# Setup, first three slots and last two slots issued as one list per engine

## The diff under test

The four compute engines and the SyncE DMA queue each get a `prologue` list, which holds the setup and slots (0, 0) to (0, 2) interleaved, and an `epilogue` list for slots (7, 2), (7, 3) and the feed-forward part of the last unit; the slots between (3 to 29) stay as they were. Each setup step has a semaphore of its own. The clears on GpSimd are cut into pieces, those of `q_diag` are written as float32, and most stand ahead of the first layer norm. The load of `w_stage` is cut in two and `state_mask` is loaded later. `pj_nat` gets memory of its own and other scratch moves to other buffers. The scaled query and key weights are written in lane order by VectorE, so that ScalarE's copy is contiguous. The scaling of the output weights and their low part move from VectorE to GpSimd, their high part to ScalarE.

The diff, cut to its core:

```diff
@@ -200,15 +207,17 @@
 
 
         fc_nat = relu_sq[:].rearrange("p g n -> p (g n)").rearrange("p (t n) -> p t n", t=HT)
-        pj_nat = masked[:, 1].rearrange("p g n -> p (g n)").rearrange("p (t n) -> p t n", t=KT)
+        pj_nat = sb("pj_nat", [P, KT, HID])
         qk_nat = y_both[:, 0:2]
-        fc_below = k_stack[:, 1].rearrange("p g c t n -> p (g c t n)").rearrange("p (t n) -> p t n", t=HT)
-
+        fc_below = sq_l[:].rearrange("p g n -> p (g n)").rearrange("p (t n) -> p t n", t=HT)
+        fc_abs = sq_h[:].rearrange("p g n -> p (g n)").rearrange("p (t n) -> p t n", t=HT)
+        pj_abs = sq_h[:].rearrange("p g n -> p (g n)").rearrange("p (t n) -> p t n", t=KT)
...
@@ -421,30 +478,58 @@
                 load(*unit_after(b, u, 3))
                 store(*prev)
 
+            def load_weights():
+
+                sp.dma_start(shapes_sb[:], shapes).then_inc(shapes_loaded, 16)
+                w_src = w_qkvz_t.rearrange("(t p) n -> p t n", p=P)
+                sp.dma_start(w_stage[:, :, 0:2 * D], w_src[:, :, 0:2 * D]).then_inc(w_cols_loaded, 16)
+                sp.dma_start(w_stage[:, :, 2 * D:2 * D + LOGITS], w_src[:, :, 2 * D:]).then_inc(w_rest_loaded, 16)
+                load(0, 1)
+                sp.dma_start(low_rank_sb[:], low_rank).then_inc(low_rank_loaded, 16)
+                for s in range(2):
+                    lanes = shapes[:, 2 * P:3 * P].rearrange("(g s e) n -> s e g n", g=4, s=2)[s]
+                    sp.dma_start(state_mask[64 * s:64 * s + 64, 0, :], lanes).then_inc(lanes_loaded, 16)
+                sp.dma_start(wo_stage[:], wo_t.rearrange("(t p) n -> p t n", p=P)).then_inc(wo_loaded, 16)
+                load(0, 2)
+
+            def prologue():
+                turn_tokens(0, 0)
+                load(0, 3)
...
-            nc.gpsimd.memset(state_diag[:], 0.0).then_inc(zeroed, 1)
-            nc.gpsimd.memset(ones[:], 1.0).then_inc(zeroed, 1)
-            nc.gpsimd.memset(z3[:], 0.0).then_inc(zeroed, 1)
-            normalise(0, 0, 0)
-            normalise(0, 0, 1)
-            xt_low(0, 0)
-            pool.wait_ge(heads_loaded, 16 * 5)
-            nc.gpsimd.tensor_copy(state_mask[:, 1], state_mask[:, 0]).then_inc(mask_doubled, 1)
-            nc.gpsimd.memset(v_pad[:], 0.0).then_inc(zeroed, 1)
-            nc.gpsimd.memset(q_diag[:], 0.0).then_inc(zeroed, 1)
-            pool.wait_ge(setup_v, V_FC_SCALES)
-            below(fc_nat, HT, fc_scale, fc_below)
-            pool.wait_ge(setup_v, V_PJ_SCALES)
-            below(pj_nat, KT, pj_scale, pj_below)
-            pool.wait_ge(zeroed, 5)
...
+            def clear_first():
+
+                nc.gpsimd.memset(ones[:], 1.0).then_inc(ones_set, 1)
+                nc.gpsimd.memset(state_diag[:], 0.0).then_inc(state_cleared, 1)
+                nc.gpsimd.memset(z3[:], 0.0).then_inc(z3_cleared, 1)
+
+            def clear_rank():
+                nc.gpsimd.memset(rank_nat, 0.0).then_inc(rank_cleared, 1)
+
+            def clear_values(half):
+                nc.gpsimd.memset(v_pad[:, half], 0.0).then_inc(v_cleared, 1)
+
+            def clear_queries(par, half):
+
+                both = q_diag[:, par].rearrange("p g s n -> p (g s n)").bitcast(F32)
+                nc.gpsimd.memset(both[:, 1024 * half:1024 * half + 1024], 0.0).then_inc(q_cleared[par], 1)
+
...
+            def prologue():
+                clear_first()
+                clear_queries(0, 0)
+                clear_values(0)
+                clear_rank()
+                clear_queries(1, 0)
+                clear_values(1)
+                clear_queries(1, 1)
+                normalise(0, 0, 0)
+                normalise(0, 0, 1)
+                xt_low(0, 0)
+                normalise(0, 1, 0)
+                normalise(0, 1, 1)
+                clear_queries(0, 1)
+                xt_low(0, 1)
+                fc_lows(0)
+                fc_lows(1)
+                repeat_z(0, 0)
+                proj_lows(0)
+                repeat_decay(0, 0)
+                proj_lows(1)
+                normalise(0, 2, 0)
+                normalise(0, 2, 1)
+                repeat_z(0, 1)
+                double_lanes()
+                xt_low(0, 2)
...
+            def output_scaled():
+
+                pool.wait_ge(inv_proj_done, 1)
+                pool.wait_ge(wo_loaded, 16)
+                nc.gpsimd.tensor_tensor(wo_stage[:], wo_stage[:], inv_proj[:].unsqueeze(1).to_broadcast([P, KT, D]),
+                                        ALU.mult).then_inc(wo_scaled_done, 1)
+
...
+            def columns_high(w):
+
+                act.wait_ge(w_scaled_done, w + 1)
+                nc.scalar.activation(wqk[:, 0, :, w * D:(w + 1) * D], w_lane[:, w], ACT.Copy).then_inc(wqk_h_done, 1)
+
...
+            def scale_columns(w):
+
+                dve.wait_ge(w_cols_loaded, 16)
+                dve.wait_ge(head_rows_done, w + 1)
+                cols = slice(w * D, (w + 1) * D)
                 for t in range(KT):
-                    cols = w_stage[:, t, 0:2 * D]
-                    count(nc.vector.tensor_tensor(cols, cols, hid_bank[0][:], ALU.mult))
-                assert steps[0] == V_W_STAGE
+                    last = nc.vector.tensor_tensor(w_lane[:, w, t].rearrange("p (o s e g) -> p o s e g", s=2, e=HD, g=4),
+                                                   by_lane(w_stage[:, t, cols]), by_lane(row_banks[w][:, 0:D]), ALU.mult)
+                last.then_inc(w_scaled_done, 1)
...
+            def prologue():
+                clear_sums()
+                stats_of(0, 0)
+                waits_for_stats(0, 0)
+                moments_of(0, 0)
+                scalars_of(0, 0)
+                row_maxima()
+                refine_rstd(0, 0)
+                write_switch()
+                decay_columns()
+                head_powers()
+                token_maxima()
+                stats_of(0, 1)
+                scale_columns(0)
+                waits_for_stats(0, 1)
+                moments_of(0, 1)
+                write_columns()
+                scalars_of(0, 1)
+                stats_of(0, 2)
+                gate_maxima()
+                refine_rstd(0, 1)
+                scale_columns(1)
+                waits_for_stats(0, 2)
+                moments_of(0, 2)
+                group_limits()
+                scalars_of(0, 2)
+                columns_low(0)
...
+                sums_before(0, 1)
+                mask(0, 0, 0, 2)
+                mask(0, 0, 0, 3)
+                mask(0, 0, 1, 0)
+                clip_log(0, 1)
+                refine_rstd(0, 3)
+                projection_scale()
+                decay_output(0, 1)
+                z_low(0, 1)
...
+            def prologue():
+                head_sum()
+                write_sums()
+                head_rows(0)
+                head_rows(1)
+                group_sums()
+                rank_products()
+                queries_t(0, 0)
+                unscale_sum()
+                values_gates(0, 0, 0)
+                keys(0, 0)
+                rank_weights(0)
+                reach_row()
+                values_gates(0, 0, 1)
+                rank_weights(1)
+                queries_t(0, 1)
+                cumulate(0, 0)
+                fc_weights(0)
+                values_gates(0, 1, 0)
+                fc_weights(1)
+                decay_rows(0, 0)
+                values_gates(0, 1, 1)
+                fc_weights(2)
+                fc_weights(3)
+                keys(0, 1)
+                proj_weights(0)
+                proj_weights(1)
+                scores(0, 0, 0, 0)
+                hidden(0, 0, 0)
+                proj_weights(2)
+                scores(0, 0, 0, 1)
+                hidden(0, 0, 1)
+                proj_scale_row()
+                scores(0, 0, 0, 2)
+                scores(0, 0, 0, 3)
+                proj_weights(3)
+                hidden(0, 0, 2)
+                scores(0, 0, 1, 0)
+                cumulate(0, 1)
+                scores(0, 0, 1, 1)
+                hidden(0, 0, 3)
+                state_update(0, 0, 0)
+                values(0, 0, 0)
+                carried(0, 0, 0)
+                scores(0, 0, 1, 2)
+                queries_t(0, 2)
+                scores(0, 0, 1, 3)
+                projected(0, 0, 0)
+                decay_rows(0, 1)
+                state_update(0, 0, 1)
+                values(0, 0, 1)
+                carried(0, 0, 1)
+                keys(0, 2)
...
+            def epilogue():
+                hidden(7, 1, 0)
+                queries_t(7, 3)
+                scores(7, 2, 0, 0)
+                keys(7, 3)
+                scores(7, 2, 0, 1)
+                hidden(7, 1, 1)
...
```

More of the change, by code:

```diff
@@ L431, in _ @@
[L431 to L444, removed]
@@ L448, in _ @@
+            def epilogue():
+                stack_queries(7, 3)
+                turn_keys(7, 3)
+                stack_keys(7, 3)
+                store(7, 1)
+                store(7, 2)
+                store(7, 3)
+            load(0, 0)
+            load_weights()
```

(253 more changed lines are left out.)

969 lines of the change are left out of this document (630 added, 339 removed).

## The program it belongs to

```python
xn = _layernorm(x)
# attention, per head (H = 16, d = 16)
Q, K, V = xn @ Wq.T, xn @ Wk.T, xn @ Wv.T
g = clip(sigmoid(xn_heads @ gw.T), 1e-06)
Gc = exp(clip(cumsum(log(g), axis=1), -30, 30)) + 1e-06
R = silu(K @ sw.T)
S = cumsum(KV * R / Gc, axis=1) * Gc
attn = einsum('blhd,blhde->blhe', Q, S) @ Wo.T
# feed-forward: ternary weights with a scale per row, and a rank-16 path
h = bitlinear(xn, w_fc) + gate * (xn @ v.T @ fast_b.T @ u.T)
ffn = bitlinear(maximum(h, 0) ** 2, w_proj)
out = x + attn + ffn
```

## The kernel as it stood

| what | value |
|---|---|
| time of the kernel, median of three runs | 721.43 us |
| time of the profiled execution | 721.03 us |
| its span in the profile | 718.9 us |
| PE (TensorE) busy | 670.3 us, 93% |
| DVE (VectorE) busy | 497.0 us, 69% |
| ACT (ScalarE) busy | 432.1 us, 60% |
| POOL (GpSimd) busy | 367.6 us, 51% |
| share of the chain of waits by engine | PE 79%, SP queue 7%, DVE 4%, issue 4%, DMA 3%, ACT 1% |

### Profiler output for the unedited kernel

The page is one execution under the profiler, slowest core; times in us unless marked ns, Lnnn a source line. Parts: engine busy times, 40 slices in busy tenths (PEclk is TensorE's granted clock), DMA queues, the critical chain, the costliest instruction groups (busy, mean ns, idle before and its releaser), DMA issues.

```text
span 718.9 us, 22073 instructions
## 1 busy us (share of the span) xinstructions
PE 670.3 (93%) x8088; PEld 584.9 (81%) x8088; DVE 497.0 (69%) x1284; ACT 432.1 (60%) x996; POOL 367.6 (51%) x468
## 2 busy tenths in 40 slices
PE   0748799999999999999999999999999999999995
PEld 0637688888888888888888888888888888888874
DVE  6765776677677676677677776677676776667662
ACT  4234566666766666666766666666766666666644
POOL 6822466544554556544454556544454556554342
PEclk9978899999999999999999999999999999999999
DMA  8022343444444444445344444444344444334300
GB/s 283 0 75 59 92 105 106 98 105 111 107 107 110 105 109 104 104 98 119 100 105 111 108 108 102 111 90 118 103 106 103 116 104 109 104 92 116 86 20 31
DMA packets 145563, 72.60 MB, mean 101 GB/s; under 512 B 77344, under 2 KB 144928, under 8 KB 145456
## 3 DMA queue, kind: packets, MB, share of 16 engines
q1 hardware_dynamic: 143216, 68.57, 37.8%
q10 hardware_dynamic: 2240, 2.62, 1.1%
HBM read 12.43 MB, written 8.39 MB: 29 GB/s over the span
## 4 chain that ended last, share of the span: by engine, by line
PE 79%; SPq 7%; DVE 4%; issue 4%; DMA 3%; ACT 1%; POOL 1%; POOLq 0%; ACTq 0%; DVEq 0%
PE y_bank L1630 13%; PE hid_b L1612 7%; PE hid_a L1612 7%; PE attn_bank L1581 7%; PE front_b L1508 6%; PE front_a L1492 6%; PE y_bank L1644 5%; PE front_b L1476 5%; PE attn_bank L1595 4%; PE score_a L1551 4%; PE score_b L1551 3%; SPq L372 3%; SPq L412 3%; PE attn_bank L1566 3%; PE hid_b L1614 2%
## 5 line engine op out<-in xcount | busy, mean ns | idle before, releaser
L533 POOL TENSOR_TENSOR state_diag<-state,state_mask 128x256 f32<-128x256 f32 x56 | 41.4, 738 | 232.0 <-DVE state L1278 167.4
L1260 DVE TENSOR_TENSOR masked<-score_a,shapes_sb 128x512 f32<-128x512 f32 x128 | 88.2, 689 | 84.0 <-PE score_a L1551 84.0
L1630 PE MATMUL y_bank<-wproj_t,sq_h 128*128 128x256 f16 x512 | 118.6, 273 | 3.3 <-DVE sq_l L1302 3.3
L1630 PE MATMUL y_bank<-wproj_t,sq_l 128*128 128x256 f16 x512 | 118.6, 273 | 0.0
L1302 DVE TENSOR_TENSOR sq_l<-relu_sq,sq_h 128x512 f16<-128x512 f32 x128 | 91.0, 712 | 12.8 <-issue 4.9
L1260 DVE TENSOR_TENSOR masked<-score_b,shapes_sb 128x512 f32<-128x512 f32 x128 | 87.9, 686 | 0.2 <-PE score_b L1551 0.2
L781 ACT ACTIVATE relu_sq<-relu_sq 128x512 f32<-128x512 f32 x128 | 80.5, 631 | 2.9
L772 ACT ACTIVATE sq_h<-relu_sq 128x512 f16<-128x512 f32 x128 | 77.5, 633 | 0.1
L1612 PE MATMUL hid_a<-xt,wfc_t 128*128 128x256 f16 x512 | 75.6, 275 | 0.0
L1612 PE MATMUL hid_b<-xt,wfc_t 128*128 128x256 f16 x512 | 75.0, 274 | 0.0
L1581 PE MATMUL attn_bank<-masked,v_pad 128*32 128x128 f32 x2048 | 67.7, 273 | 0.0
(11 more groups left out here) (196 smaller groups left out, 1694.5 us busy)
## 6 DMA issues: line engine op xcount, KB each, us to landing
q_diag<-q SPq DMA_DIRECT2D x256, 64.0 KB, 2.7
k_stack<-k SPq DMA_DIRECT2D x256, 64.0 KB, 2.6
x_sb<-in_x SPq DMA_DIRECT2D x32, 256.0 KB, 3.0
out_y<-y_both SPq DMA_DIRECT2D x32, 256.0 KB, 3.3
relu_sq<-in_w_fc ACTq DMA_DIRECT2D x1, 1024.0 KB, 10.9
masked<-in_w_proj ACTq DMA_DIRECT2D x1, 1024.0 KB, 13.8
w_stage<-in_w_qkvz_t SPq DMA_DIRECT2D x1, 784.0 KB, 8.0
y_both<-in_w_qk ACTq DMA_DIRECT2D x1, 512.0 KB, 4.7
```

What stands on the lines that cost most here:

```text
L1260: nc.vector.tensor_tensor(masked[:, c, g].rearrange("p (h n) -> p h n", h=4), score_bank[g % 2][:].rearrange("p (h n) -> p h n", h=4), cau ...
L1630: last = mm(y_bank[:, c * D:(c + 1) * D], part[:, q, at:at + P], wproj_t[:, 2 * q + i], start=(q == i == c == n == 0), stop=False, skip_gr ...
```

## On the chip

The edit saved 3.8% of the run time.

The changed kernel takes 693.18 us, the median of four runs (692.83 to 693.53); the kernel before took 720.85 us over the four runs beside and ahead of them (719.76 to 721.92). The ratio is 0.9616, with a 95% interval of 0.9599 to 0.9634.

The account below looks back on a forecast made before the run. TensorE was taken to bound the kernel nearly everywhere with unchanged work; some 15 us of start idle time, 2 to 3 us from the clock and 2 us at the end made about 19 us: 702 us, range 692 to 713 us.

Parts of the forecast that it names:

- The stall of VectorE: Setup: a tiny 128x4 integer operation takes 8.26 us beside GpSimd's clears; nearly all 8 us lies before the first projections.
- The idle time at the start: First 80 us: TensorE idle for 38.6 us; of the 24 us not held by loads, some 15 us go.
- first units' work filling TensorE: Start: first units' projections, hidden layers and scores fill TensorE while VectorE and ScalarE prepare ternary weights; no size of its own.
- some 15 us at the start stay: Start: some 15 us of TensorE's idle time remain, the DMA engines being 80% busy with loads in the first 20 us.
- The clock: Start: a steadier granted clock for TensorE helps by 2 to 3 us.
- some 8 us of stretched matmuls: From 40 to 80 us: estimated matmul time stretched by granted clocks of 0.66 and 0.89, some 8 us.
- The tail: End: interleaving fills 2 to 3 us of TensorE's idle time, seen as 2.7 us in one stretch; 2 us counted.
- The danger that it named: Start: an early entry waiting for a late producer delays the scores; no start gain, 725 us; slower given 0.05.

## Afterwards

### Why the prediction was right, and where its terms were off

The forecast was 702 us within 692 to 713, and 693.18 us was measured, 1.2 us above the lower bound; 19 us of gain were forecast and 27.7 measured. The main cause is the one forecast: the work of TensorE stayed, and its idle time at both ends went. Its idle time fell by 23.0 us, from 48.6 to 25.6, and its 8088 matmuls took 4.3 us less in sum. By the start of the output of unit 3, the fourth of 32, the changed kernel is 20.7 us ahead, by that of the last unit 27.3 us. Every term of the sum came out larger than forecast, and a step that it did not name, the order of the setup, is worth 6.4 us. Without that step 21.3 us would be left to all the rest of the change, if the steps simply add. So the forecast's 19 us lies near what the steps that it named brought, and that the measured time still fell into the range is in part luck.

**The stall of VectorE.** The forecast said that a tiny operation stood still for 8.26 us beside GpSimd's clears and that nearly all of it lay on the path to the first projections. With only the clears moved and written as float32, the kernel before took 713.94 instead of 720.19 us, and its first queries started 6.9 us earlier. The step held. What it took for granted, that the new clears are what removes the stall, holds only for the kernel before: with the old clears put back into the changed kernel the time was 693.33 us. There the operation comes ahead of the clears, and what the clears hold up instead for 5.44 us has slack: in the profile unit 3's output comes 0.9 us later. An earlier wait alone was no cure either: with one semaphore split in the kernel before, so that the tiny operation ran ahead of the clears, the stall passed to the next such instruction (8.52 us) and the time stayed at 719.63 us, against 720.43 us.

**The idle time at the start.** The forecast gave 15 us for all of it, the stall among it; TensorE's idle time in the first 80 us fell by 18.3 us (38.6 to 20.2). The mechanism that it named beside the stall, first units' work filling TensorE while others prepare the ternary weights, carries only a third of the 20.7 us (6.25): with the slots taken out of the setup and issued behind it, the kernel took 700.01 us, 6.8 us more. Even of the 6.0 us between the spans of these two profiles, idle time is the smaller part, 2.3 us; the other 3.7 us are longer busy time, at a lower granted clock. As much came from a step that the forecast did not name, the order of the setup itself. Before, VectorE's list had the wait for the sums of |w_fc| ahead of the projections' weights; with that order put back, and the first slots still issued behind the setup, VectorE waited 7.82 us there and the kernel took 706.37 us, 6.4 us more.

The forecast also held that some 15 us at the start stay, because the DMA engines are busy with loads. In the changed kernel TensorE is indeed idle for 14.0 of the first 20 us, but the loads do not force that: with the slots issued behind the setup it is idle for 9.65 us there, with the DMA engines 80% busy.

**The clock.** The forecast gave 2 to 3 us to a steadier clock. The busy time of the same 8088 matmuls fell by 4.3 us, with the granted clock over the first 80 us at 0.98 of full speed instead of 0.89. In the kernel before it is at 0.50, the lower of its two levels (1.2 instead of 2.4 GHz), from 42 to 48 us and from 52 to 58 us, behind 4 us in which TensorE was busy for 0.42 us, and 4 us in which it was busy for 0.94 us. In the changed kernel it falls to 0.50 only from 44 to 46 us, behind 4 us with 1.1 us of work. Nearly all of the gain, 3.7 us, came with the slots laid into the setup: with them issued behind it the busy time was 669.7 us and the clock 0.89. The forecast's estimate of some 8 us of stretched matmuls does not come out of its rows: 11.53 us at 0.66 and 13.73 us at 0.89 give some 5.4 us, an estimate too.

**The tail.** This term was the one most mis-sized: 2 to 3 us forecast, 2 of them in the sum. With the tail of before put back the kernel took 697.01 us, 3.8 us more; in the profiles the tail list brings the last unit's output 5.2 us earlier, and 6.7 us where the clock also falls under the old tail's last matmuls (to 0.62 in one profile). The forecast took it from one stretch of 10 us that had 2.7 us of idle time and left out above all the 8.9 us behind it, in which TensorE was idle for 5.4 us. Over the last 39 us its busy time rose from 29.96 to 34.30 us.

**The danger that it named.** An early entry that waits for a late producer did happen: VectorE's list has the statistics of unit 2 ahead of a maximum that the first projections need, and waits there until 17.3 us for a load. The first queries start at 22.83 us; without the interleaved entries they start at 18.50 us. It left the start's gain at 20.7 us instead of undoing it. Whether moving this one entry would bring the difference was not tried.

### What to carry to other kernels

Where an engine waits in the setup, look for what stands ahead in its list and does not have to: here the wait for a load that the first products don't need was worth as much as laying whole slots into the setup. Take a stall's worth from the step that ends the wait behind it, and expect it to pass to the next instruction of the same kind when only the first one is moved out of the way. Count idle time at an end over the whole tail, to the last instruction, not in the one stretch where it shows. Read the busy time along with the idle time: here laying slots into the setup took 3.7 us off the busy time of unchanged matmuls and 2.3 us off the idle time.

### What the runs showed of the hardware

In these traces VectorE operations that scale one SBUF tensor by constants last until a running clear of GpSimd ends, however small they are: `head_pow` in the kernel before to 18.65 us (clear to 18.62); `sw_diag` to 18.85 (18.82) with one semaphore split, so that `head_pow` ran earlier; `neg_mean` to 18.69 (18.66) in the changed kernel with the clears of before put back. Operations with a PSUM input ran beside a clear (0.16 us for a scaling in the kernel before at 10.19 us, beside the clear that began at 9.96), and so did one with two SBUF inputs (`head_un` with the semaphore split, 0.16 us at 10.26 us, beside the clear from 10.16 to 11.96). The Trainium skill, SBUF — State Buffer, "Who interferes with whom", says that GpSimd and VectorE share a pair of SBUF ports which whoever starts first keeps for its whole instruction, that `tensor_scalar` can take it, and that an operation with two SBUF inputs collides only with a GpSimd instruction that reads SBUF; the traces agree for the clears.

```profile
10.19 0.16 DVE L920 TENSOR_SCALAR head_pow<-score_a 128x4 f32<-128x4 f32 x1 [0.82 <-PE score_a L1372]
```

Whether a waiting operation gets in between two clears in a row went either way. `head_pow` and `sw_diag` began during the clear of v_pad, which ended at 11.76 and 11.96 us, and lasted through that of q_diag. In the changed kernel the clears are cut into pieces of 0.95 us. With its first slots issued behind the setup, `neg_mean` of unit 0 began at 5.40 us during one of them, and lasted to 6.79, the end of the next (6.77). With the sums of |w_fc| moved first as well, it began at 5.23 us during the same piece and ended with it, at 5.90 us (5.88), while the next one ran on to 6.79:

```profile
4.93 0.95 POOL L661 MEMSET v_pad<- 128x1024 f32 x1
5.23 0.67 DVE L1355 TENSOR_SCALAR neg_mean<-moments 128x2 f32<-128x2 f32 x1
...
5.81 0.98 POOL L666 MEMSET q_diag<- 128x1024 f32 x1
```

For GpSimd's reading instructions one row differs from the rule cited above. Lines of the changed kernel's timeline:

```profile
35.71 2.84 POOL L700 TENSOR_SCALAR y_both<-pj_nat,pj_scale 128x1024 f16<-128x1024 f32 x1 [0.65 <-DVE pj_scale L1353]
35.81 1.04 DVE L1542 TENSOR_TENSOR before<-before,log_den 128x16 f32<-128x16 f32 x1
```

An addition with two SBUF inputs took 1.04 us, where the same line took 0.18 us at its shortest, but it ended at 36.85 us, 1.7 us before the GpSimd instruction that had started first. What released it is not shown.

A clear's time on GpSimd went by elements and not by bytes: the same 16 KB of each partition took 6.92 us as 8192 float16 in the kernel before and 3.52 us as 4096 float32 with the clears alone changed.
